# Attention with a square-sum guard: the last three pairs of heads by chunks of queries, an even stream of projections, square sums six steps later

### What does this kernel compute?

```python
# part 1, per sequence x: 2048 x 1024 (16 heads of 64)
q, k, v = x @ wq + bq, x @ wk + bk, x @ wv + bv     # split into 16 heads
q, k = rope(q, k)
attn = softmax(q @ k.T * 64 ** -0.5)                # full, 2048 x 2048 for each head
x = layernorm(x + (attn @ v) @ wo + bo)
x_in = x
# part 2, two layers (8 heads of 64, windows of 512)
for l in range(2):
    q, k, v = split(shift_token(x) @ wqkv[l])
    q, k = rotary_xpos(l2norm(q) * q_scale[l], l2norm(k) * k_scale[l])
    x = x + local_attention(q, k, v) @ wo[l]        # causal, this window and the one before
    h = layernorm(shift_token(x)) * ln_g[l] + ln_b[l]
    a, g = split(h @ w1[l] + b1[l])
    x = x + (a * gelu(g)) @ w2[l] + b2[l]
out = layernorm(x_in + x)
```

### Which lines change?

The last three pairs (5, 6, 7) are swept together by chunks of queries: chunk 0 of each, then chunk 1, and so on. Their K and Q need buffers of their own, at two places where values of finished pairs lay. All projections of pairs 1 to 7 and the second half of V form one queue that is given out at an even rate: 1.5 matmuls a step for the first 128 steps, then 408 over 208 steps, and behind them W at 1 or 2 a step, so that twelve output tiles are scheduled in the loop. A square sum is taken at the earliest six steps behind its K or Q, and is put between the matmuls of another job in the other of the two banks. The square root of the guard (GA) is a step of its own, three steps behind G1. LayerNorm steps of W come three steps later. The query and key weights of layer 0 are loaded in two halves, the second during the last chunk of pair 7; the first xpos table and its scaling come later too, and the first load of V weights waits for the second tile of x.

```diff
--- before.py
+++ after.py
@@ -160,8 +160,12 @@
 
 MM = {"V": 8, "K": 8, "Q": 8, "s": 1, "W": 8, "X": 8, "v": 8, "k": 8, "q": 8, "o": 4, "h": 8, "Y": 8}
 
-PAIR_JOBS = [("K", 0), ("K", 1), ("K", 2), ("s", 4), ("K", 3), ("s", 5), ("Q", 0), ("s", 6), ("Q", 1), ("s", 7),
-             ("Q", 2), ("s", 0), ("Q", 3), ("s", 1), ("s", 2), ("s", 3)]
+SWEPT = 5
+
+VSPREAD = {1: (2, 7, 7), 2: (2, 7, 7), 3: (1, 3, 5), 4: (1, 3, 5)}
+
+QK_BUF = (0, 1, 0, 1, 2, 0, 3, 1)
+
 LAYER_TILES = [[(4, 0, 0, 512)], [(5, 128, 0, 384), (7, 384, 384, 128)], [(6, 256, 0, 256), (1, 0, 256, 256)],
                [(3, 0, 0, 512)], [(2, 0, 0, 384), (0, 0, 384, 128)]]
 
...
@@ -191,14 +195,25 @@
         self.attention()
         self.layer(0)
         self.layer(1)
+        self.renumber()
         self.index = {j: g for g, j in enumerate(self.jobs)}
+
+    def renumber(self):
+
+        order = [g for st in self.steps for g in st.done]
+        at = {g: k for k, g in enumerate(order)}
+        self.jobs = [self.jobs[g] for g in order]
+        self.banks = [self.banks[g] for g in order]
+        for st in self.steps:
+            st.segs = [(at[g], m0, m1) for g, m0, m1 in st.segs]
+            st.done = [at[g] for g in st.done]
 
     def bank(self, job):
 
...
         if self.wide:
             self.turn = (self.turn + 1) % 4
             return 4 + self.turn
-        return 13 - max(6, self.banks[-1]) if self.banks else 6
+        return 6 if self.left.get(6, -2) <= self.left.get(7, -2) else 7
 
     def now(self):
         return len(self.steps)
@@ -211,9 +226,19 @@
         s = Step()
         now = self.now()
         s.tr, s.qk, s.mlp, s.w2, s.nk = tr, qk, mlp, w2, nk
+        if self.open is not None and qk is not None and not self.wide:
+            other = 13 - self.banks[self.open[0]]
+            i = next((i for i, (_, job) in enumerate(self.queue) if job[0] == "s" and self.squared(job)), None)
+            if i is not None and self.left.get(other, -2) + 1 <= now:
+                s.segs.append((len(self.jobs), 0, 1))
+                s.done.append(len(self.jobs))
+                self.jobs.append(self.queue.pop(i)[1])
+                self.banks.append(other)
+                self.left[other] = now + 1
+                mm -= 1
         while mm > 0:
             if self.open is None:
-                i = next((i for i, (ready, _) in enumerate(self.queue) if ready <= now), None)
+                i = next((i for i, (ready, job) in enumerate(self.queue) if ready <= now and self.squared(job)), None)
                 if i is None or (len(s.done) > 1 and not self.wide):
 
                     break
@@ -231,6 +256,7 @@
             mm -= 2 if self.jobs[g][0] in "hX" else m1 - m0
             if m1 == end:
                 s.done.append(g)
+                self.left[self.banks[g]] = now + (2 if self.jobs[g][0] in "KQ" else 1)
                 self.open = None
             else:
                 self.open[1] = m1
@@ -252,13 +278,21 @@
         self.steps.append(s)
         for g in s.done:
             self.ended[self.jobs[g]] = now
-            self.left[self.banks[g]] = now + (2 if self.jobs[g][0] in "KQ" else 1)
             self.follow(self.jobs[g], now)
         for u in s.av:
             if self.units[u][-1]:
                 self.closed(self.units[u][0], now)
         return s
 
+    def squared(self, job):
+
+        kind, l, a, b = job
+        if kind == "K" and a > 0:
+            return a in self.free
+        if kind != "s" or a == 0:
+            return True
+        return self.ended.get(("K", 0, a, b - 4) if b >= 4 else ("Q", 0, a, b), self.now()) + 6 <= self.now()
+
     def mm_left(self):
         return sum(2 if j[0] in "hX" else MM[j[0]] for _, j in self.queue) + (self.open[2] - self.open[1] if self.open else 0)
 
@@ -267,10 +301,12 @@
         kind, l, a, b = job
         if kind == "s" and b == 3:
             self.later[now + 1].append(("G1", 0, a))
-            self.later[now + 3].append(("G2", 0, a))
+            self.later[now + (4 if a else 1)].append(("GA", 0, a))
+            self.later[now + (6 if a else 3)].append(("G2", 0, a))
+            self.ended[("G2", a)] = now + (6 if a else 3)
         elif kind == "W" and b == 1:
-            self.later[now + 1].append(("L1", 0, a))
-            self.lns.append((now + 3, 0, a, "X"))
+            self.later[now + (4 if a < 12 else 1)].append(("L1", 0, a))
+            self.lns.append((now + (6 if a < 12 else 3), 0, a, "X"))
         elif kind == "o" and b == 1:
             self.later[now + (4 if a < 12 else 3)].append(("L1", l + 1, a))
             self.lns.append((now + (6 if a < 12 else 5), l + 1, a, "h"))
@@ -317,41 +353,36 @@
         self.loaded = len(self.jobs)
 
     def attention(self):
-        for p in range(NP - 2):
-            if p < 4:
-                for t in range(4 * p + 4, min(4 * p + 8, NT)):
-                    self.push("V", 0, t, 1)
-            for kind, c in PAIR_JOBS:
-                self.push(kind, 0, p + 1, c)
-            self.pairs([(p, j) for j in range(4)], 60, 3)
-
-        for kind, c in PAIR_JOBS:
-            self.push(kind, 0, NP - 1, c)
-        self.pairs([(6, 0), (6, 1), (6, 2)], 42, 3)
-        for p, j in ((7, 0), (7, 1), (7, 2), (6, 3), (7, 3)):
+
+        tiles = iter(range(4, NT))
+        for p in range(1, NP):
+            for c in range(8):
+                kind, c4 = ("K", c) if c < 4 else ("Q", c - 4)
+                self.push(kind, 0, p, c4)
+                self.push("s", 0, p, c4 + (4 if kind == "K" else 0))
+                for _ in range(VSPREAD.get(p, ()).count(c)):
+                    self.push("V", 0, next(tiles), 1)
+        order = [(p, j) for p in range(SWEPT) for j in range(4)] + [(p, j) for j in range(4) for p in range(SWEPT, NP)]
+        total, given, s = self.mm_left(), 0, 0
+        done = {2: (0, 3), 3: (1, 3), 4: (1, 3), 5: (2, 3), 6: (2, 3), 7: (3, 3)}
+        for p, j in order:
+            self.free = [a for a in range(NP) if a < 2 or done[a] in order[:order.index((p, j))]]
             n = len(self.chunks)
             self.chunks.append(("g", 0, p, j))
             for kt in range(NT):
                 u = len(self.units)
                 self.units.append((n, kt, kt == 0, kt == NT - 1))
-                self.step(3, qk=u)
+                if given < total:
+                    want = 96 * (s // 64) + -(-96 * min(s % 64 + 1, 60) // 60) if s < 128 else 192 + -(-408 * (s - 127) // 208)
+                    self.step(min(3, want - given), qk=u)
+                    given = total - self.mm_left()
+                else:
+                    self.step(1 + s % 2, qk=u)
+                s += 1
+            if (j == 3 and p < SWEPT) or (j == 0 and SWEPT <= p < NP - 1):
+                assert self.ended.get(("G2", p + 1), 9999) < self.now(), (p, j)
         while self.pend:
             self.step(8)
-
-    def pairs(self, chunks, steps, most):
-
-        total = self.mm_left()
-        given = 0
-        for s, ((p, j), kt) in enumerate(itertools.product(chunks, range(NT))):
-            if kt == 0:
-                n = len(self.chunks)
-                self.chunks.append(("g", 0, p, j))
-            u = len(self.units)
-            self.units.append((n, kt, kt == 0, kt == NT - 1))
...
@@ -586,8 +617,8 @@
         m.OT = [at(83 + 4 * c, T, BF16) for c in range(NP)]
         m.XIN = [at(k, D, F32) for k in (83, 87, 91, 95, 105, 109, 123, 127)]
         m.XC = [at(99 + 2 * i, D, BF16) for i in range(3)]
-        m.QT = [at(115 + 8 * i, T, BF16) for i in range(2)]
-        m.KT = [at(119 + 8 * i, T, BF16) for i in range(2)]
+        m.QT = [at(k, T, BF16) for k in (115, 123, 35, 43)]
+        m.KT = [at(k, T, BF16) for k in (119, 127, 39, 47)]
         m.WV = [at(131 + 8 * i, NF * 512, BF16) for i in range(2)]
         m.WO = at(131, NF * D, BF16)
         m.COS, m.SIN = at(147, T, F32), at(155, T, F32)
...
@@ -731,8 +765,6 @@
             for l in range(2):
                 e.dma_start(out=spill_x1[l][0:1, 512:1024], in_=dins["zrow"]).then_inc(s.D_z, 16)
 
-            e.wait_ge(s.T_av, 384)
-            e.dma_start(out=m.TAB[0], in_=dins["xpos"][0]).then_inc(s.D_tab0, 16)
             job_done(e, "Q", 0, NP - 1, 3)
             e.dma_start(out=m.BO, in_=dins["bo"]).then_inc(s.D_bo, 16)
             e.wait_ge(s.V_rb, 64)
@@ -825,6 +857,7 @@
         def gpsimd_program(e):
             own, sq, xr, xb = Count(), Count(), Count(), Count()
             e.dma_start(out=m.WQK[0], in_=dins["wqk"][0]).then_inc(s.D_qk0, 16)
+            e.wait_ge(D_x[1], 16)
             e.dma_start(out=m.WV[0], in_=dins["wv"][0]).then_inc(s.D_wv0, 16)
             e.memset(m.Vall[:, :, 64:128], 1.0).then_inc(s.P_one, 1)
             normed = {}
...
@@ -848,13 +882,27 @@
                     kind, l, a, b = CHUNKS[n]
                     if kind == "g" and b == 0 and i == 3:
                         gpsimd_weights(e, a)
-                    if kind == "g" and a == NP - 1 and b == 0 and i == 6:
```

(47 more changed lines are left out.)

### What does the profiler show before the change?

One profiled execution on the slowest core, in us unless ns is written; L12 is line 12 of the kernel. 1 busy time (PEld: TensorE's weight loads), 2 busy tenths in 40 slices (PEclk: granted clock), 3 DMA queues, 4 the chain that ended last, 5 costly groups with the idle time before them and its releaser, 6 DMA issues.

```text
span 2324.7 us, 33611 instructions; the slowest of 8 cores (2307.6 to 2324.7 us)
## 1 busy us (share of the span) xinstructions
PE 2093.3 (90%) x10320; PEld 851.1 (37%) x10320; DVE 1160.8 (50%) x1791; ACT 1122.8 (48%) x1316; POOL 676.1 (29%) x558
## 2 busy tenths in 40 slices
PE   6999999999889778877899999997877789999998
PEld 3323222222223333333444444443333334444443
DVE  5665566566657856676422221115777642222455
ACT  2588888988787155665322211225666531222100
POOL 3243244333524554320110002226432011000353
PEclk9999999999899887789999999999999999999999
DMA  8100020300113241234472214424023448221343
GB/s 238 23 10 1 10 46 2 64 10 19 46 38 105 94 128 47 77 92 135 115 117 44 39 19 100 146 90 110 28 82 99 136 114 124 37 45 19 112 169 127
DMA packets 51929, 177.68 MB, mean 76 GB/s; under 512 B 6704, under 2 KB 7088, under 8 KB 49584
## 3 DMA queue, kind: packets, MB, share of 16 engines
q1 hardware_dynamic: 36640, 124.15, 16.0%
q0 software_dynamic: 15120, 51.39, 13.7%
HBM read 184.95 MB, written 41.95 MB: 98 GB/s over the span
## 4 chain that ended last, share of the span: by engine, by line
PE 74%; DVE 10%; issue 7%; ACT 3%; DMA 3%; POOL 1%; SPq 1%; DVEq 0%; ACTq 0%; POOLq 0%
PE PS L1229 24%; PE PS L1244 13%; PE PS L1106 9%; PE PS L1043 6%; PE PS L1149 5%; PE PS L1190 3%; PE PS L1186 2%; PE PS L1141 2%; PE PS L1162 2%; PE PS L1118 2%; PE PS L1196 2%; DMA spill_x<-ARENA 1%; PE PS L1054 1%; DVE ARENA L1418 1%; ACT ARENA L1516 1%
## 5 line engine op out<-in xcount | busy, mean ns | idle before, releaser
L1516 ACT ACTIVATE ARENA<-PS,gbias 128x1024 bf16<-128x1024 f32 x512 | 552.4, 1114 | 97.4 <-PE PS L1044 95.9
L1229 PE MATMUL PS<-ARENA 128*128 128x512 bf16 x2688 | 586.6, 381 | 0.0
L1229 PEld LDWEIGHTS PS<-ARENA 128*128 128x128 bf16 x2688 | 263.8, 98 | 318.1 <-issue 5.9
L1337 DVE SCALAR_TENSOR_TENSOR ARENA<-PS,b_s,ARENA 128x512 bf16<-128x512 f32 x168 | 125.9, 751 | 433.4 <-ACT ARENA L1589 433.2
L1589 ACT ACTIVATE ARENA<-PS,b_s 128x512 f32<-128x512 f32 x168 | 115.2, 687 | 437.5 <-PE PS L1229 437.4
L1106 PE MATMUL PS<-ARENA 128*128 128x512 bf16 x1024 | 309.1, 389 | 9.0 <-ACT ARENA L1516 7.8
L1244 PE MATMUL PS<-ARENA 128*128 128x512 bf16 x1408 | 306.5, 379 | 4.4 <-DVE ARENA L1331 4.4
L1043 PE MATMUL PS<-ARENA 64*128 64x512 bf16 x512 | 201.4, 393 | 10.0 <-ACT ARENA L1516 8.6
L1044 PE MATMUL PS<-ARENA 64*128 64x512 bf16 x512 | 202.1, 395 | 0.0
L1244 PEld LDWEIGHTS PS<-ARENA 128*128 128x128 bf16 x1408 | 137.0, 98 | 167.7 <-issue 5.3
L937 POOL DMA_DIRECT2D ARENA<-l_w x36 | 19.0, 528 | 593.3 <-PE PS L1229 592.4
(11 more groups left out here) (125 smaller groups left out, 2625.9 us busy)
## 6 DMA issues: line engine op xcount, KB each, us to landing
ARENA<-spill_x SPq DMA_DIRECT2D x80, 512.0 KB, 4.4
spill_x<-ARENA SPq DMA_DIRECT2D x64, 512.0 KB, 2.8
ARENA<-l_w POOLq DMA_DIRECT2D x44, 512.0 KB, 6.5
ARENA<-x SPq DMA_DIRECT2D x32, 512.0 KB, 7.7
ARENA<-l_w POOLq DMA_DIRECT2D x44, 256.0 KB, 10.7
ARENA<-xpos SPq DMA_DIRECT2D x8, 1024.0 KB, 8.1
ARENA<-spill_x SPq DMA_DIRECT2D x32, 256.0 KB, 3.1
out<-ARENA SPq DMA_DIRECT2D x16, 512.0 KB, 2.7
```

Of the source, the lines that this page charges most:

```text
L1229: k = e.matmul(bank(2 * p + ag), m.W1[cc % 4][:, c * 256 + ag * 128:c * 256 + ag * 128 + 128], m.XW[b][:, c, :], start=c == 0, stop=c == 7)
L1337: e.scalar_tensor_tensor(m.H2[b][cc], bank(2 * mlp_pair(i)[0]), b1c[:, cc:cc + 1], m.GL[i % 3], ALU.add, ALU.mult).then_inc(s.V_h2, 1)
L1516: e.activation(exps(u), bank(2 * (u % 2), 2), AF.Exp, bias=gbias[a % 2][:, b:b + 1], scale=GSCALE).then_inc(s.S_exp, 1)
```

### How fast was the old version?

| | before |
|---|---|
| median of 3 runs | 2315.92 us |
| profiled execution, its own time | 2326.27 us |
| its span (slowest core) | 2324.7 us |
| TensorE busy | 2093.3 us (90%) |
| VectorE busy | 1160.8 us (50%) |
| ScalarE busy | 1122.8 us (48%) |
| GpSimd busy | 676.1 us (29%) |
| global exponentials, 512 | 552.4 us, 1114 ns each |
| chain that ended last | TensorE 74%, VectorE 10%, issue 7% |

### What was predicted before the run?

TensorE was taken to bound the attention loop. From 2316 us, 30 us less of loop losses, 4 us less behind the loop and 4 us of new waits gave 2286 us, range 2262 to 2311.

### Faster or slower?

Change in run time: +0.61%.

The changed kernel took 2327.79, 2329.55 and 2333.01 us, the kernel before 2315.83 and 2315.92 us: the ratio is 1.0061, 95% interval 1.0032 to 1.0091. The change made the kernel slower by 0.6%, where 1.3% faster was forecast. It stayed within 2%, as expected, but the sign and the size are wrong.

What follows compares the result with a forecast made beforehand.

Steps and rivals of the forecast that it cites:

- the fall of the loop's losses: Global attention loop: TensorE's losses fall from 48 to 18 us, 30 us less.
- That TensorE bounds the loop, at 0.215 us a matmul: Global attention loop: about 2824 matmuls at 0.215 us take 607 us, against 570 us of exponentials, so TensorE bounds it.
- The floor that ScalarE sets: Each loop step: an exponential takes ScalarE 1.115 us, just below the 1.19 us of about 5.5 matmuls on TensorE.
- The loop itself: Global attention: exponentials run from near 102 to near 757 us, 655 us, with ten output tiles already fitting in.
- That square sums taken later lose nearly all of their 18.3 us of waits: Global attention loop: square sums issued later lose nearly all of the 18.3 us they wait for GpSimd.
- That the even stream takes some 12 us more of losses out of the loop: Global attention loop: about 5.5 matmuls a step remove the thin stretch at 600 to 660 us, about 10 us; some jitter stays.
- That moved matmuls are paid in the loop: Two more output tiles in the loop: 7 us of their matmuls go into the TensorE-bound loop.
- That moving them out relieves the start of layer 0 by 4 us: Behind the loop: evictions and normalizations of two output tiles leave the stretch where VectorE is busy, 4 us net gain.
- The counter-case: Loop and layer 0: steps wait for exponentials, the clock dips, local weights and table loaded later stall layer 0; 2322 us.

### Why was the prediction wrong?

The prediction was 2286 us, 30 us less: the losses of the attention loop were to fall from 48 to 18 us, and the start of layer 0 to gain 4 us, against 4 us of new waits. Measured was a kernel slower by 0.6% (ratio 1.0061, 1.0032 to 1.0091). The step that failed is the fall of the loop's losses. Against a price of 0.861 us a step and 0.215 us for each filling matmul, with 1.0 us for a step without filling, they were 48.4 us before and 48.7 us after, and the loop took 669.0 us instead of 666.1.

The main cause has two parts. In the loop of global attention the change took 16 us of losses away where projections and square sums fill the steps (42.0 us before, 25.9 us after), and put 15 us back where the output projection fills them (6.4 us before, 21.6 us after). There its first matmul waits three times for a chunk that GpSimd normalizes (9.1 us, before once 1.3 us), and the granted clock is at its lower level for 10 us where it never was before. Behind the loop some 7 us more were lost to an order on VectorE: with that order alone put right the changed kernel came to a ratio of 1.0019 (1.0008 to 1.0031).

- **That TensorE bounds the loop, at 0.215 us a matmul, was right.** Each filling matmul lengthens the distance of two exponentials by just that, 1.076, 1.292 and 1.507 us for one, two and three. The floor that ScalarE sets was mis-sized: 1.114 us is the duration of an exponential, and they start every 1.0 us. So a step with one matmul already costs TensorE's price, and only the steps with none waste anything, 0.14 us each: 100 such steps before, 60 after, a gain of 6 us from the whole even stream. The Trainium skill, page "ScalarE: Activation LUTs", section "What ACT_TABLE_LOAD costs", gives an overlap of some 93 ns between two ACTIVATEs that follow at once; the trace agrees, with 114 ns (1.114 less 1.0).
- **The loop itself was taken too short.** The prediction had it from 102 to 757 us, 655 us, with ten output tiles in it. The exponentials run from 85.8 to 752.8 us on the same core, 667 us, with nine tiles and the tenth begun. By the prediction's own 607 us of matmuls about 60 us were lost and not 48. Of these, 14 us are the 100 steps without filling.
- **That square sums taken later lose nearly all of their 18.3 us of waits failed as a term of the sum.** Those waits did go. But the kernel before with this part of the change alone has a loop of 668.0 us against 666.1: its losses fell by only 3.9 us, since ScalarE then waited 10 to 28 us, depending on the core, for the guard of the next pair (the bound of its exponentials, which needs the last square sum), where it had waited 4.5 to 6.1 us. The slower giving out that came with it made the work 5.8 us dearer, with 42 more steps left empty. In the changed kernel, where the root of the guard stands three steps further on, the waits for the guard are 1.9 us. There K and Q jobs wait 12.4 us instead for a bank that holds a square sum, until VectorE has taken its maximum. The whole cost of the square sums was measured by making them all but free in both kernels: the loop of before falls from 666.1 to 639.8 us, that of the changed kernel from 669.0 to 653.9 us. So they cost 26.3 us before and 15.1 us after: 11.2 us saved, not 18.
- **That the even stream takes some 12 us more of losses out of the loop was right for one stretch and failed for the loop.** With free square sums the rest of the change costs 14.1 us (653.9 against 639.8). Ahead of the output projection the changed kernel then loses less than that of before (12.3 us against 15.6), from it on it loses 20.8 us against 6.5. The plan gives the output projection out at one or two matmuls a step, so that it runs dry before each new chunk of queries; before, it was given out at up to three a step and had a backlog from its first chunk on. The jobs of K and Q do meet a tighter cycle of two banks: when a chunk ends, VectorE copies it (1.22 us) and takes four reciprocals (0.92 us each), and the next job waits. But this is not the difference: with reciprocals replaced by a cheap operation the changed loop shrank by 13.0 us and that of before by 10.7. The Trainium skill, page "Perfetto Trace Analysis", section "Tensor Engine Instruction (MATMUL, LD_WEIGHTS)", calls VectorE's queue a strict FIFO; the trace agrees, with K and Q jobs waiting 12.4 us for a 0.68 us maximum that stands behind a burst.
- **That moved matmuls are paid in the loop was right in kind; 7 us was the gross size.** The plan moves 31 matmuls in, 6.7 us at 0.215 us each, and three transposed tiles; with the steps that are no longer empty the work of the loop is 2.6 us dearer. With two tiles put back behind the loop it is 1.2 us shorter, which is not clear of noise.
- **That moving them out relieves the start of layer 0 by 4 us was wrong in sign.** VectorE was relieved (18.9 of 30 us busy at 750 to 780 us, 26.0 before), and the first local exponential came 8.2 us earlier. But with two tiles less the plan reached the projections of window 1 earlier, and VectorE met the first rotation of that window ahead of the eviction of a transposed tile. That rotation needs a buffer which GpSimd frees only after it has scaled the table of window 1, and the table was still being loaded. VectorE stood for 9.98 us with the bank full, and TensorE for 11.0 us. Two tiles put back made layer 0 start 10 us earlier in all (ratio 1.0011, 0.9984 to 1.0037), and holding window 1 back until the last transposed tile, with the tiles where the change has them, gave 7 us.
- **The counter-case was right in part, and its 2322 us lay outside the stated range.** It named stalls at layer 0 by data loaded later, waits for exponentials and a lower clock. The stall at the start of layer 0 came, at a table whose load the change did not move. Waits for exponentials fell: in one core's stretch from 132 to 660 us from 13.0 to 5.2 us. The time at the lower clock fell as well, from 26 to 12 us in the loop.

What stays open: the 15 us in the stretch of the output projection are read from the traces, step by step; no run starts it earlier or gives it out faster. The waits for GpSimd are some 8 us of them. The 10 us at the lower clock cost at most 5 us, as an estimate (they would be half as long at full clock). In the whole kernel some 3 us of the 9.0 us by which the median span grew arise later than the 13th local exponential of layer 0, and no run takes them apart.

### What carries over to other kernels?

A wait that is taken away at one place of a tight cycle of engines (here TensorE, VectorE, GpSimd and two banks) is worth what remains after the next one in the ring; price it by a run or a trace with that cost removed altogether, in both kernels, and not by the wait's own length. Price a stage by the distance of starts, not by durations, and cut its losses into stretches by the plan: a total that stays the same can be 16 us won in one stretch and 15 us lost in the next. Work that is spread thin leaves no backlog, and then every first piece of it meets the wait for its producer. Before moving work out of a stretch, look which wait ends last there: where an in-order engine will stop for a load, what counts is what stands behind it in its queue.

### What did the runs show of the hardware?

- Exponentials of 128 x 1024 last 1.114 us and start every 1.0 us back to back.
- Two score matmuls of 64 rows each start at the same time, and the next matmul follows 0.32 us later; the four matmuls of a step, two of 64 rows and two of 128, cost 0.861 us. That is as much as four at 0.215 us. So by this estimate the pair side by side gains nothing here over one after the other; no run issues them so.
- The granted clock was at its lower level (1.2 GHz) for 26 us of the loop before and for 12 us after (medians of the cores). The 14 us less are worth at most 7 us, as an estimate, and they are part of the balance above. Ahead of the output projection the time at the lower level went from 26 to 0 us, from it on from 0 to 10 us; on the slowest core one part at the lower level, 6.8 us long, began at 637.3 us, while TensorE waited 4.25 us for GpSimd.
